# A vision layer's attention stage: four value groups in one stand on TensorE

**Profile.** The page is one execution under the profiler, slowest core; times in us unless marked ns, Lnnn a source line. Parts: engine busy times, 40 slices in busy tenths (PEclk is TensorE's granted clock), DMA queues, the critical chain, the costliest instruction groups (busy, mean ns, idle before and its releaser), DMA issues. The chain is left out here.

```text
span 1536.4 us, 55835 instructions
## 1 busy us (share of the span) xinstructions
PE 1452.3 (95%) x16430; PEld 1155.4 (75%) x16430; DVE 1155.3 (75%) x3477; ACT 1174.3 (76%) x2882; POOL 996.9 (65%) x1619
## 2 busy tenths in 40 slices
PE   4799999999999999999999999999999995888897
PEld 3677777777777777777777777777777763777775
DVE  1477777777777777777777777777777774899996
ACT  0377778877777777877788787778787774888886
POOL 4656666666666666666666666666666623899995
PEclk9799999999999999999999999999999997899999
DMA  7766666666666666666666666666666501344442
GB/s 162 142 127 140 138 138 138 138 138 138 138 137 137 138 139 139 139 138 139 138 137 137 137 137 138 137 137 137 138 138 139 106 17 42 99 115 113 115 114 75
DMA packets 257687, 195.53 MB, mean 127 GB/s; under 512 B 25520, under 2 KB 257328, under 8 KB 257648
## 3 DMA queue, kind: packets, MB, share of 16 engines
q1 hardware_dynamic: 257648, 195.05, 60.3%
HBM read 91.39 MB, written 25.69 MB: 76 GB/s over the span
## 5 line engine op out<-in xcount | busy, mean ns | idle before, releaser
L501 DVE TENSOR_REDUCE rmax<-bank 98x2 f32<-98x392 f32 x1024 | 529.9, 559 | 158.9 <-PE bank L643 152.7
L394 ACT ACTIVATE probs<-two_banks 98x392 f32<-98x392 f32 x1024 | 478.9, 494 | 93.2 <-PE two_banks L651 93.1
L316 POOL COPY xcol<-xin 96x392 f32<-96x392 f32 x512 | 425.7, 861 | 18.6 <-DMA xin<-in_x 11.3
L686 PE MATMUL bank<-xstep,w_embed 128*128 128x196 f32 x1536 | 366.7, 348 | 12.0 <-DMA xstep<-xcol 9.8
L643 PEld LDWEIGHTS bank<-kT,qT 64*98 64x98 f32 x2048 | 223.0, 161 | 128.4 <-issue 79.9
L643 PE MATMUL bank<-kT,qT 64*98 64x196 f32 x2048 | 309.8, 270 | 7.5 <-ACT probs L394 3.1
L651 PE MATMUL two_banks<-qT,kT 64*98 64x196 f32 x2048 | 302.0, 270 | 1.4 <-ACT probs L394 1.2
L686 PEld LDWEIGHTS bank<-xstep,w_embed 128*128 128x128 f32 x1536 | 250.1, 192 | 19.1 <-issue 8.3
L625 PE MATMUL bank<-probs,vpad 98*32 98x196 f32 x4096 | 223.1, 335 | 0.0
L651 PEld LDWEIGHTS two_banks<-qT,kT 64*98 64x98 f32 x2048 | 212.5, 160 | 3.9 <-ACT probs L394 2.5
L325 POOL TENSOR_TENSOR kst<-xn,kst 98x256 fp32r<-98x256 f32 x128 | 94.1, 736 | 133.4 <-ACT kst L382 133.4
(11 more groups left out here) (102 smaller groups left out, 2607.1 us busy)
## 6 DMA issues: line engine op xcount, KB each, us to landing
xin<-in_x SPq DMA_DIRECT2D x384, 196.0 KB, 3.4
xstep<-xcol SPq DMA_DIRECT2D x768, 98.0 KB, 2.8
h_spill<-hT SPq DMA_DIRECT2D x128, 98.0 KB, 1.8
hin<-h_spill SPq DMA_DIRECT2D x64, 196.0 KB, 2.5
out<-fin SPq DMA_DIRECT2D x64, 196.0 KB
qT<-mT SPq DMA_DIRECT2D x128, 6.1 KB
oT<-in_L_tok_w SPq DMA_DIRECT2D x1, 384.0 KB, 3.7
oT<-in_L_attn_wo SPq DMA_DIRECT2D x1, 256.0 KB, 3.0
```

The source lines that it names most:

```text
L316: pool.tensor_copy(xcol[a.place % 2][:, per * j:per * j + per, :], columns[:, per * j:per * j + per, :]).then_inc(gathered, 1)
L394: nc.scalar.activation(probs[u // 2][:, e::2, :], P_SC[e][0:HALF, 0:2 * TOK], ACT.Exp)\
L501: nc.vector.reduce_max(rmax[a.place % 2][:, it, first:first + 2], P_MAX[u % 2][0:HALF, 0:2 * TOK].rearrange("p (q j) -> p q j", q=2), AX.X)\
L686: i = nc.tensor.matmul(P_EMB[:, 0:TOK].rearrange("p (f i) -> p f i", f=SPLIT), w_embed[:, step, :], xstep[a.place % 2][:, c, :, col:col + ...
```

**Timings so far.**

| | before |
|---|---|
| median of 3 runs | 1536.69 us (1535.68 to 1537.9) |
| the profiled execution | 1538.22 us, span 1536.4 us |
| PE busy | 1452.3 us (95%) |
| ACT, DVE, POOL busy | 1174.3, 1155.3, 996.9 us (76%, 75%, 65%) |
| PE busy in a stretch of 95 us of the attention stage (504 to 599 us) | 94.93 us |
| ACT, DVE, POOL busy in the same stretch | 75.83, 71.99, 61.19 us |
| granted TensorE clock in the same stretch | 1.00 of full speed |

**Reference program.**

```python
h = tokens(x)                                  # 16x16 patches, 768 -> 128, plus bias
h = h + attn(layernorm(h))
h = h + ffn(layernorm(h))

# attn: 8 heads; q, k, v are 16 -> 64 per head
dots = einsum('bhie,bhje->bhij', q, k) * SCALE # 196 x 196 for each head
attn = softmax(dots, axis=-1)
out = einsum('bhij,bhje->bhie', attn, v)
out = out.transpose(0, 2, 1, 3).reshape(b, p, h * e) @ wo.T
# batch norm over all images and tokens, then relu
mean, var = out.mean(axis=(0, 1)), out.var(axis=(0, 1))
out = relu((out - mean) * rsqrt(var + eps) * gamma + beta)

# ffn: Haar transform of tokens and channels; its low band is interpolated to
# 128 channels, goes through 128 -> 512 (gelu) -> 64, and is transformed back
```

**Change tried.** The value groups 0 to 3 of the image behind stand together after the first scores; the stand ahead of the last scores is gone. Since groups 0 and 1 are now read one period later, group 0 gets a second probability buffer, used by every other image. The room for it comes from the feed-forward weights: they are made in a part of `oT` that is still unused, written to DRAM, and read back at the start of the feed-forward stage. The last two embedding steps go ahead of the projection, and ScalarE copies their results in that order.

```diff
+        ffn1_dram = nc.dram_tensor("ffn1_spill", [E, HID], F32, kind="Internal").ap()
+        ffn2_dram = nc.dram_tensor("ffn2_spill", [128, HT * FEAT], F32, kind="Internal").ap()
...
-        probs = [sb(f"probs{k}", [HALF, 4, TOK]) for k in range(QUARTERS)]
+        probs = [sb(f"probs{k}", [HALF, 4, TOK]) for k in range(QUARTERS + 1)]
...
+        ffn1_made = oT[:, 5504:5504 + HID]
+        ffn2_made = oT[:, 5504 + HID:5504 + HID + HT * FEAT].rearrange("p (k f) -> p k f", k=HT)
...
# ScalarE
+                act.wait_ge(setup_dve, 4 + HT + 1 + 1 + 2)
+                act.dma_start(ffn1_dram, ffn1_made).then_inc(ffn_saved, 16)
+                act.dma_start(ffn2_dram, ffn2_made.rearrange("p k f -> p (k f)")).then_inc(ffn_saved, 16)
+                def buffer(t, g):
+                    return probs[QUARTERS if g == 0 and t.place % 2 else g]
...
                 def exp_unit(t, u):
                     act.wait_ge(scored, t.total(UNITS, u + 1))
-                    if u % 2 == 0 and t.after(1):
-                        act.wait_ge(weighted, t.total(4, u // 2 - 3))
+                    if u == 0 and t.after(2):
+                        act.wait_ge(weighted, t.plus(-2).total(4, 1))
+                    if u in (2, 4, 6) and t.after(1):
+                        act.wait_ge(weighted, t.plus(-1).total(4, u // 2 + 1))
...
-                    if behind.exists():
-                        act.wait_ge(projected, behind.total(1, 1))
-                        nc.scalar.activation(oT[:, bass.ds(behind.index * TOK, TOK)], P_MIX[:, 0:TOK],
-                                             ACT.Copy).then_inc(o_ready, 1)
                     if fresh.exists():
...

+                    if behind.exists():
+                        act.wait_ge(projected, behind.total(1, 1))
+                        if behind.fixed and behind.index == 0:
+                            act.wait_ge(ffn_saved, 32)
+                        nc.scalar.activation(oT[:, bass.ds(behind.index * TOK, TOK)], P_MIX[:, 0:TOK],
+                                             ACT.Copy).then_inc(o_ready, 1)
...
# TensorE
                     if behind.exists():
-                        weigh(behind, 2)
-                        weigh(behind, 3)
+                        for g in range(QUARTERS):
+                            weigh(behind, g)
...
-                    if t.exists():
-                        weigh(t, 0)
-                        weigh(t, 1)
 
                     both_scores(t, 3)
+                    if fresh.exists():
+                        embed(fresh, 4, 2)
                     if behind.exists():
                         project(behind)
-                    if fresh.exists():
-                        embed(fresh, 4, 2)
...
# feed-forward stage, SyncE, then TensorE
+                sp.dma_start(w_ffn1[:, :], ffn1_dram).then_inc(ffn_back, 16)
+                sp.dma_start(w_ffn2[:, :, :].rearrange("p k f -> p (k f)"), ffn2_dram).then_inc(ffn_back, 16)
...
+                pe.wait_ge(ffn_back, 32)
```

More of the change, by code:

```diff
@@ L96, in vit_layer @@
         w_out = sb("w_out", [E, E])
-        w_ffn1 = sb("w_ffn1", [E, HID])
-        w_ffn2 = sb("w_ffn2", [128, HT, FEAT])
         b_ffn1 = sb("b_ffn1", [128, HT])
@@ L147, in vit_layer @@
         rows_ready = sem("rows_ready")
+        ffn_saved = sem("ffn_saved")
         setup_pe = sem("setup_pe")
@@ L390, in exp_unit @@
                     act.wait_ge(scored, t.total(UNITS, u + 1))
-                    if u % 2 == 0 and t.after(1):
-                        act.wait_ge(weighted, t.total(4, u // 2 - 3))
+                    if u == 0 and t.after(2):
+                        act.wait_ge(weighted, t.plus(-2).total(4, 1))
+                    if u in (2, 4, 6) and t.after(1):
+                        act.wait_ge(weighted, t.plus(-1).total(4, u // 2 + 1))
                     e = 1 - u % 2
-                    nc.scalar.activation(probs[u // 2][:, e::2, :], P_SC[e][0:HALF, 0:2 * TOK], ACT.Exp)\
+                    nc.scalar.activation(buffer(t, u // 2)[:, e::2, :], P_SC[e][0:HALF, 0:2 * TOK], ACT.Exp)\
                         .then_inc(probs_ready, 1)
@@ L485, in _ @@
                 for k in range(HT):
-                    nc.vector.tensor_scalar(w_ffn2[:, k, :], bank[4][:, FEAT * k:FEAT * k + FEAT], 0.5, None,
+                    nc.vector.tensor_scalar(ffn2_made[:, k, :], bank[4][:, FEAT * k:FEAT * k + FEAT], 0.5, None,
                                             ALU.mult).then_inc(setup_dve, 1)
@@ L491, in _ @@
                 turned(7, w_out[:, :], bank[6][:, 0:E])
-                turned(8, w_ffn1[:, :], bank[7][:, :])
+                turned(8, ffn1_made, bank[7][:, :])
                 turned(9, w_q[:, :], bank[5][:, 0:E])
@@ L625, in weigh @@
                         i = nc.tensor.matmul(P_Y[32 * hh:32 * hh + 32, TOK * grp:TOK * grp + TOK],
-                                             vpad[a.place][:, jt, 4 * grp + hh, :], probs[g][:, hh, :],
+                                             vpad[a.place][:, jt, 4 * grp + hh, :],
+                                             probs[QUARTERS if g == 0 and a.place % 2 else g][:, hh, :],
                                              start=(jt == 0), stop=(jt == 1), skip_group_check=True)
@@ L828, in vit_layer @@
         fin = [sb(f"fin{k}", [HALF, 4, E]) for k in range(2)]
+        w_ffn1 = sb("w_ffn1", [E, HID])
+        w_ffn2 = sb("w_ffn2", [128, HT, FEAT])
+        ffn_back = sem("ffn_back")
         Q_T, Q_D, Q_H = bank[0:4], bank[4], two_banks
```

**Forecast.** TensorE was taken to bound the attention stage, busy all the time at about 9.4 us per image. 0.15 less 0.07 us, times 128, saves about 11 us, less 1 us: 1527 us, between 1514 and 1539 us.

**Outcome.** Slower: a run takes 1.1% more time than it did.

The kernel became slower: 1556.07 us median (1555.23 to 1558.39, 4 runs) against 1536.77 us, ratio 1.0108 with a 95% interval of 1.0074 to 1.0141. The range of 1514 to 1539 us does not hold it. The profiled execution of the changed kernel took 1555.88 us, its span 1554.0 us, 17.6 us more than before.

What follows compares the result with a forecast made beforehand.

Steps and rivals of the forecast that it cites:

- The gain of the merged stand: TensorE's value instructions: 16 appended to the other stand cost 0.65 to 0.71 us, not 0.80; with exponentials, 0.12 to 0.18 us saved.
- waiting for exponentials: Scores behind the first value stand wait for ScalarE in half the images; a stand twice as long hides it, about 0.03 us.
- The swapped embedding and projection, and the swapped copies on ScalarE, just fit: no stall: TensorE and ScalarE in the attention stage: the new order of steps and copies was claimed to add no wait.
- strongest way to the other side: VectorE wait 0.2 us, projection's copy late for turning the shift: 0.05 us more per image, kernel 1543 us; slower 0.11.
- The wait on VectorE: Next image's first scores wait about 0.1 us for VectorE's last two maxima; 0.07 us per image in the sum.
- the sum: Whole kernel: 0.15 less 0.07 us, times 128 images, about 11 us saved, less 1 us: 1527 us.
- The parked weights: At the stage change, the parked weights cost about 1 us.

**Why the prediction was wrong.**

The forecast was 1527 us, 0.15 us per image saved by the value groups in one stand, less 0.07 us for a wait on VectorE, less 1 us for the feed-forward weights parked in DRAM; measured were 1556.07 us against 1536.77. The main cause is a wait that the change itself brought into TensorE's order: the change puts the last two embedding steps ahead of the projection ("the swap"), so ScalarE's copy of the projection comes late for the transpose that needs the same bank next, the turning of the shift (the negated row maxima). This cost 0.19 us per image, 21 us over 113 images; with an embedding step put ahead of the turning, which hides it, the kernel was faster than before. The second cause is a clock that fell to half in the last six images ("the drain"), about 10 us. Point by point:

**The gain of the merged stand: right.** It was to save 0.12 to 0.18 us per image, the fill and drain of one stand and some waiting for exponentials. With the value groups put back into two stands and all else of the change kept, an image took 9.700 us; with the merged stand 9.579. That is 0.12 us, at the lower end. At the stand itself, two stands of 16 instructions held TensorE for 0.80 and 0.81 us in the one kernel, and the stand of 32 for 1.46 in the other, 0.15 us less. The waiting for exponentials was only partly hidden: weight loads of the scores still waited for them in 21 of 84 images, against 42 before. The size given to this part, 0.03 us, came from no row; the stand whose scores waited took 0.86 us instead of 0.80 on average.

**"The swapped embedding and projection, and the swapped copies on ScalarE, just fit: no stall": this step failed, and it is the main cause of the steady loss.** With the swap the projection's matmuls end 1.80 us after the last scores began, instead of 1.14, and ScalarE's copy of them ends at 2.26 to 2.33 us, instead of 1.60. The next operation on that bank, the turning of the shift, starts only at 2.41 to 2.47, where the work ahead of it on TensorE let it start at 2.27 in the kernel before. With the stands put back and the swap kept, an image took 9.700 us against 9.512 in the kernel before: 0.19 us, which eats the 0.12 us of the stand. `negm`, the other thing that the turning needs, was there at 1.92 to 1.98 us in that kernel, and the first scores were on time, so the copy alone was late. With the turning moved behind one embedding step, so that TensorE has work while the copy ends, an image took 9.393 us and the kernel 1535.71 us, 0.9979 of the kernel before (0.9968 to 0.9990), against a ratio of 1.0108 for the change. The prediction gave this fit in half a sentence, without a slack. Its strongest way to the other side was this very wait, but with 0.05 us per image in net; it named the mechanism and thought it unlikely.

Most of the lateness is made on TensorE and not in ScalarE's order: the projection is over 0.66 us later, and so is the copy. In half of the images the copy starts 0.13 us after the projection's end; in the other half ScalarE is still at the embedding's copy, and it starts 0.05 to 0.07 us later than that.

The Trainium skill, "TensorE: Matmul & The Clock Gate", section "Architectural detail: the array is 16× 32×32, not 1× 128×128", has it that ScalarE is strictly first in, first out. The trace agrees: the projection's matmuls end at 663.15, and ScalarE starts their copy at 663.33, behind the embedding's copy that it began at 663.01.

**The merged stand can't have its gain without that wait, unless the order around it is changed.** With the merged stand and no swap the kernel took 1557.14 us and an image 9.578, no better: the last scores come 0.8 us sooner, the projection then waits for the copy of the turned queries out of the same bank (it starts at 0.75 us instead of 0.54), and all behind it comes late. So the swap only traded one wait on that bank for another. It also means that the two prices don't simply add up: the swap costs 0.19 us with two stands and nothing with one, and merging the stands saves 0.12 us with the swap and costs 0.07 without it.

**The wait on VectorE, 0.07 us per image: it wasn't there.** The maxima end 1.67 us after the last scores began, not 1.79, and the next first scores start at 1.73 in two of four images, as before, and at 1.81 and 1.92 in the others. That delay doesn't follow the maxima, which are through at the same time in all four. It costs little here: in three of the four the turning waits for the copy anyway, and in the fourth it starts 0.04 us later than the copy alone would let it. Nor is `negm`, which GpSimd made 0.25 to 0.31 us later than before, the main cause: made by VectorE, 0.2 us sooner, it left the kernel at a ratio of 1.0095 (1.0064 to 1.0126) and an image at 9.562 us. But it came only 0.02 to 0.09 us ahead of the copy's end, so in the changed kernel an earlier copy alone would not have given back the whole wait. No run tried that.

**The drain wasn't in the sum: 11 of the 17.6 us.** The prediction multiplied one image by 128 (0.08 us times 128 is 10 us and not 11; its image of about 9.4 us took 9.51). In the last six images TensorE has no embedding to do, its clock fell to half at 1264 us, and the drain took 60.7 us instead of 49.3. With the two stands put back the clock stayed at 1.00 and the drain took 49.3 us. With the merged stand, and the embedding steps repeated on old data in the last five periods, the clock stayed at 1.00 too, the drain took 55.2 us and the kernel 1551.13, a ratio of 1.0054; the same repetition in the kernel before lengthened its drain from 49.3 to 53.4. So about 10 us of the drain are the clock (60.7 less 55.2, plus 4.1, if the repetition costs the same in both kernels), and about 2 us are left, which the longer serial step would explain.

Why the merged stand lets the clock fall and two stands don't stays open. In the traces it fell early in all four kernels that have the merged stand and no repeated steps, and in neither kernel with two stands. But TensorE was busy 8.22 of the 10 us up to the fall, and 8.22 of 10 as well in a stretch of the kernel before in which the clock stayed. The kernel before may not be safe from it either: of its 31 executions that were timed beside the experiments, six took 1546.4 to 1548.6 us at a mean granted clock of 0.967 to 0.973, and the other 25 took 1536.0 to 1541.9 us at 0.975 to 0.984. Where in those six the clock was low isn't known, as none of them has a trace.

The Trainium skill, "TensorE: Matmul & The Clock Gate", section "What's actually happening", says that "the default state is throttled, and activity releases the throttle". The runs with the repeated steps agree: more activity, clock 1.00.

**The parked weights: about 1 us was expected, none is seen.** No run has the parking as its only change. The feed-forward stage took 250.5 us in the trace of the change with repeated steps and 250.7 without the swap, both with the weights read back, and 251.2 in the kernel before; the 1.5 us more of the changed kernel are within what the kernels with weights read back show among themselves (250.5 to 252.8).

In sum, the difference of the two spans by the traces: the swap's wait +0.19 us for 113 images is +21 us, the merged stand -0.12 us is -14, the drain +11, the feed-forward stage +1.5, the start -2.8 (it varied from 158.2 to 162.4 us among the kernels). Unrounded this gives the 17.6 us, as it must, since these are parts of the same two spans.

**What to carry to other kernels.**

When a change moves the order on a saturated engine, follow each buffer that two steps share in turn, here the one bank for turned keys, turned queries, the projection and the shift, and write down when its copy out ends; here a fit that was given without any slack missed by 0.14 to 0.19 us per image. A gain per image is not a gain times 128: the first and the last images run other programs, and a clock that falls in the drain can cost as much as the steady part brings. Where a wait has several semaphores, take the one named by the profile as a suspect, and hide or move it before building on it. The cheapest cure may be independent work put ahead of the wait, and not a faster releaser: one embedding step there was worth 0.19 us per image, a faster `negm` 0.02.

**What the runs showed of the hardware that was not expected.**

- The clock fell with TensorE busy more than 80% of the time: 8.22 us in the 10 up to the fall at 1264.1 us. The longest idle time of its matmuls there is 0.59 us, ahead of the second turning of queries. In the kernel before it stayed with the same 8.22 us in 10.
- More matmuls made the kernel shorter: the repeated embedding steps took the changed kernel from a ratio of 1.0108 to 1.0054 and its drain from 60.7 to 55.2 us, with the clock at 1.00 in it.
- Where the transpose waited for the copy, its matmul started 0.14 to 0.15 us after the copy's end in three of four images: 663.66 to 663.80, and 663.12 to 663.27 with two stands. In the fourth image with two stands it was 0.05 us.
- In the changed kernel the first scores come late at the head of TensorE's loop of four periods (1.92 us after the last scores, against 1.73), with nothing that the profile names ("issue"). In the kernel before, and with the two stands put back and the swap kept, it was 1.73 in all four. What takes this time was not isolated.
- The profile put 63 waits, 14.1 us, down to `negm`; moving `negm` gained 0.02 us per image. The copy `oT` ended later than `negm` and was not named.
